# Loading chunk 0 whole behind a contiguous x block, and placing two lo products of a chunk among the next chunk's hi products

**Trace summary.** One profiled execution on the slowest core, in us unless ns is written; L12 is line 12 of the kernel. 1 busy time (PEld: TensorE's weight loads), 2 busy tenths in 40 slices (PEclk: granted clock), 3 DMA queues, 4 the chain that ended last, 5 costly groups with the idle time before them and its releaser, 6 DMA issues.

```text
span 736.4 us, 9157 instructions
## 1 busy us (share of the span) xinstructions
PE 726.6 (99%) x3296; PEld 601.4 (82%) x3296; DVE 581.4 (79%) x723; ACT 511.4 (69%) x1304; POOL 18.6 (3%) x15
## 2 busy tenths in 40 slices
PE   8999999999999999999999999999999999999996
PEld 5788888888888888888888888888888888888885
DVE  5898987563735478888786778997898988999996
ACT  5888985744726364666474547998989888877872
POOL 1122300000000000000000000000000000000000
PEclk9999999999999999999999999999999999999999
DMA  8999995565545446777656459999989999999991
GB/s 341 426 425 422 427 406 198 191 220 216 191 163 193 149 168 229 261 267 271 219 181 249 157 216 389 382 384 387 369 327 384 369 360 379 391 373 357 356 363 31
DMA packets 35532, 217.02 MB, mean 295 GB/s; under 512 B 3616, under 2 KB 8480, under 8 KB 9760
## 3 DMA queue, kind: packets, MB, share of 16 engines
q1 hardware_dynamic: 35072, 215.79, 77.1%
q10 hardware_dynamic: 416, 0.66, 0.3%
HBM read 214.34 MB, written 2.10 MB: 294 GB/s over the span
## 4 chain that ended last, share of the span: by engine, by line
PE 96%; DMA 2%; DVE 1%; SPq 0%; ACT 0%; issue 0%; DVEq 0%
PE accA L688 14%; PE accA L678 14%; PE accA L683 14%; PE accB L678 12%; PE accB L683 12%; PE accB L688 12%; PE accC L688 6%; PE accC L678 6%; PE accC L683 6%; PE nat L711 3%; DMA raw<-in_adjT_b 2%; DVE lo L457 0%; PE nat L718 0%; SPq L283 0%; SPq L286 0%; ACT hi L332 0%
## 5 line engine op out<-in xcount | busy, mean ns | idle before, releaser
L457 DVE TENSOR_TENSOR lo<-raw,hi 128x2048 fp32r<-128x2048 f32 (+2 forms) x236 | 463.7, 1989 | 102.0 <-ACT hi L326 90.2
L326 ACT ACTIVATE hi<-raw 128x512 fp32r<-128x512 f32 x512 | 315.6, 623 | 76.5 <-DMA raw<-in_adjT_b 48.3
L678 PE MATMUL accA<-hi,x_hi 128*128 128x512 f32 x448 | 175.6, 392 | 2.2 <-ACT hi L332 2.2
L683 PE MATMUL accA<-hi,x_lo 128*128 128x512 f32 x448 | 174.4, 389 | 0.0
L688 PE MATMUL accA<-lo,x_hi 128*128 128x512 f32 x448 | 120.6, 390 | 0.0
L678 PEld LDWEIGHTS accA<-hi,x_hi 128*128 128x128 f32 x448 | 84.1, 188 | 19.8 <-DVE x_lo L465 2.6
L678 PE MATMUL accB<-hi,v_hi 128*128 128x512 f32 x256 | 100.1, 391 | 0.0
L683 PE MATMUL accB<-hi,v_lo 128*128 128x512 f32 x256 | 99.6, 389 | 0.0
L688 PEld LDWEIGHTS accA<-lo,x_hi 128*128 128x128 f32 x448 | 83.9, 188 | 18.2 <-DVE lo L457 0.8
L683 PEld LDWEIGHTS accA<-hi,x_lo 128*128 128x128 f32 x448 | 84.1, 188 | 17.0
L326 ACT ACTIVATION_READ_ACCUMULATOR hi<-raw 128x1 f32 x512 | 97.7, 191 | 0.0
(11 more groups left out here) (81 smaller groups left out, 467.8 us busy)
## 6 DMA issues: line engine op xcount, KB each, us to landing
raw<-in_adjT_b SPq DMA_DIRECT2D x137, 1024.0 KB, 6.3
raw<-in_adj_b SPq DMA_DIRECT2D x64, 1024.0 KB, 6.6
rows<-in_x_t SPq DMA_DIRECT2D x8, 256.0 KB, 10.7
out<-rows SPq DMA_DIRECT2D x7, 256.0 KB, 7.7
raw<-in_adjT_b ACTq DMA_DIRECT2D x1, 512.0 KB, 5.8
raw<-in_adjT_b SPq DMA_DIRECT2D x1, 512.0 KB, 6.6
out<-rows SPq DMA_DIRECT2D x1, 128.0 KB, 1.8
out<-rows ACTq DMA_DIRECT2D x1, 128.0 KB, 1.8
```

Of the source, the lines that this page charges most:

```text
L326: nc.scalar.activation(hi[slot][:, t], raw[slot][:, t], ACT.Copy, accum_out=to[:, TPB * K + t, C:C + 1]).then_inc(s_hi, 1)
L457: nc.vector.tensor_tensor(lo[slot][:, at], raw[slot][:, at], hi[slot][:, at], ALU.subtract).then_inc(s_lo, 1)
L678: nc.tensor.matmul(acc, r_hi[:, TPB * K + t], h[:, t], start=(first and t == 0), stop=False)
L683: nc.tensor.matmul(acc, r_lo[:, TPB * K + t], h[:, t], start=False, stop=False)
```

**Starting point.**

| what | before |
|---|---|
| time, median of 3 runs | 738.47 us (738.29 to 738.8) |
| time of the profiled execution | 738.25 us |
| span of the profiled execution | 736.4 us |
| TensorE matmul busy | 726.6 us, 99% of the span |
| VectorE busy | 581.4 us, 79% |
| ScalarE busy | 511.4 us, 69% |
| TensorE's share of the chain that ended last | 96% |
| granted clock, 0 to 20 us and 20 to 90 us | 1.00 and 1.00 |
| moved by DMA, 0 to 10, 10 to 20, 20 to 40 us | 270, 426, 424 GB/s |
| x block 0 seen by VectorE | 6.45 us |
| issue to landing of chunk 0's halves | 6.6 us (sync queue), 5.8 us (ScalarE's queue) |

**Reference program.**

```python
xw = x @ weight
scale = jnp.sum(d_list * filt * d_list, axis=0)
x = _layernorm(x + adj @ (scale[:, None] * (adj @ xw)) + bias)

A_norm  = adj   / adj.sum(axis=1, keepdims=True)      # 1 where the sum is not positive
AT_norm = adj.T / adj.T.sum(axis=1, keepdims=True)    # 1 where the sum is not positive
x = _layernorm(x + A_norm @ x @ W_in + AT_norm @ x @ W_out)
```

**Change tried.** Chunk 0 comes as one load on the sync queue, behind block 0 of `x`; its two semaphores go away. Each block of `x` is stored in device memory as 2 KB in one piece for each partition, where before it was four pieces of 512 bytes. The 16 warm-up matmuls become 13. In the first 32 chunks the lo products of tiles 2 and 3 of a chunk come behind the hi products of tiles 0 and 1 of the next one (not for chunk 0, whose lo products keep their places, and chunk 31, which ends with all of its own).

```diff
-WARM = 16
+WARM = 13
...
-        landings[slot] += 16 if n else 0
+        landings[slot] += 16
...
-        s_piece = [sem(f"first_chunk_half_loaded{h}") for h in range(2)]
...
-        def load_half(queue, h):
-
-            J, I = chunks[0]
-            at = slice(2 * h, 2 * h + 2)
-            queue.dma_start(raw[0][:, at], adjT_b[J, I, :, at]).then_inc(s_piece[h], 16)
...
-                sp.dma_start(rows[:, block_of(b)], x_t[:, block_of(b)]).then_inc(s_x[b], 16)
+                sp.dma_start(rows[:, block_of(b)], x_b[b]).then_inc(s_x[b], 16)
...
-                if n == 0:
-                    load_half(sp, 0)
-                else:
-                    load(n)
+                load(n)
...
-                if n:
-                    act.wait_ge(s_raw[slot], landed[n])
+                act.wait_ge(s_raw[slot], landed[n])
...
-                        if n == 0:
-                            act.wait_ge(s_piece[t // 2], 16)
...
-            load_half(nc.scalar, 1)
...
             def product(acc, r_hi, r_lo, K, n, first, last):
...
                 for t in range(TPB):
-                    by_hi(t)
-                    if early and t:
-                        by_lo(t - 1)
-                for t in range(TPB - 1 if early else 0, TPB):
-                    mm = by_lo(t)
+                    by_hi(acc, r_hi, r_lo, K, n, t, first)
+                for t in range(TPB):
+                    mm = by_lo(acc, r_hi, K, n, t, last)
                 return mm
+
+            def lead_hi(n, t):
+                J, I = chunks[n]
+                by_hi(z_acc[I], x_hi, x_lo, J, n, t, J == 0)
+
+            def lead_lo(n, t):
+
+                J, I = chunks[n]
+                mm = by_lo(z_acc[I], x_hi, J, n, t, n == last1[I])
+                if t == TPB - 1:
+                    mm.then_inc(s_rel, 1)
+
+            def lead_product(n):
+
+                for t in range(TPB):
+                    lead_hi(n, t)
+                    if n == 0 and t:
+                        lead_lo(n, t - 1)
+                    if n >= 2 and t < 2:
+                        lead_lo(n - 1, t + 2)
+                for t in range(TPB - 1 if n == 0 else 0, TPB if n in (0, LEAD * NB - 1) else 2):
+                    lead_lo(n, t)
...
-        "x_t": x.reshape(NT, P, F).transpose(1, 0, 2),
+        "x_b": x.reshape(NB, TPB, P, F).transpose(0, 2, 1, 3),
```

More of the change, by code:

```diff
@@ L18, with graph_kernel @@
 LINE = 4 * BLK
-WARM = 16
+WARM = 13
 LEAD = 4
-def graph_kernel(nc, x_t, adj_b, adjT_b, coef_t, W0, bias, W_in, W_out, ident_d, out):
+def graph_kernel(nc, x_b, adj_b, adjT_b, coef_t, W0, bias, W_in, W_out, ident_d, out):
     NB = adj_b.shape[0]
@@ L670, in _ @@
         def _(pe):
-            def product(acc, r_hi, r_lo, K, n, first, last):
[L673 to L691, removed]
-                for t in range(TPB):
-                    by_hi(t)
-                    if early and t:
-                        by_lo(t - 1)
-                for t in range(TPB - 1 if early else 0, TPB):
-                    mm = by_lo(t)
-                return mm
@@ new lines, in by_hi @@
+            def by_hi(acc, r_hi, r_lo, K, n, t, first):
+                h = hi[slot_of[n]]
+                if t == 0 or hi_at[n][t] > hi_at[n][t - 1]:
+                    pe.wait_ge(s_hi, hi_at[n][t])
+                nc.tensor.matmul(acc, r_hi[:, TPB * K + t], h[:, t], start=(first and t == 0), stop=False)
+                if n == 0 and t == 0:
+                    pe.wait_ge(s_x0, 2)
+                elif n in x_from and t == 0:
+                    pe.wait_ge(s_xlo, K)
+                nc.tensor.matmul(acc, r_lo[:, TPB * K + t], h[:, t], start=False, stop=False)
@@ new lines, in by_lo @@
+            def by_lo(acc, r_hi, K, n, t, last):
+                if t == 0 or lo_at[n][t] > lo_at[n][t - 1]:
+                    pe.wait_ge(s_lo, lo_at[n][t])
+                return nc.tensor.matmul(acc, r_hi[:, TPB * K + t], lo[slot_of[n]][:, t], start=False,
+                                        stop=(last and t == TPB - 1))
+            def product(acc, r_hi, r_lo, K, n, first, last):
+                for t in range(TPB):
+                    by_hi(acc, r_hi, r_lo, K, n, t, first)
+                for t in range(TPB):
+                    mm = by_lo(acc, r_hi, K, n, t, last)
+                return mm
@@ L764, in _ @@
                     pe.wait_ge(s_xhi, J)
[L765 to L774, removed]
+                if I < LEAD:
+                    lead_product(n)
+                else:
+                    first = J == (I + 1) % NB
+                    if first:
+                        pe.wait_ge(s_tz, I - 1 if I - 2 >= LEAD else I % 2 + 1)
+                    mm = product(z_acc[I], x_hi, x_lo, J, n, first, n == last1[I])
+                    if J > I:
+                        mm.then_inc(s_rel, 1)
+                    elif J == I:
+                        mm.then_inc(s_z1, 1)
+                    elif n not in HELD:
+                        o_first(n).then_inc(s_rel, 1)
                 if n in turn1:
```

**Estimate beforehand.** The prediction took the kernel to be bound by TensorE, its chain from about 20 us almost only products. Sum: 738.47 - 0.88 - 0.4 = 737.2 us, 8 times in 10 between 736.3 and 738.2.

**Effect.** About level: a run takes 0.23% less time than it did.

| what | before | after |
|---|---|---|
| time, median of 13 runs each | 738.54 us (738.29 to 738.99) | 736.84 us (736.62 to 737.0) |
| ratio, 95% interval | | 0.9977, 0.997 to 0.9984 |
| time of the profiled execution | 738.25 us | 736.94 us |
| span of the profiled execution | 736.4 us | 735.1 us |
| chunk 0 seen by ScalarE | 7.79 us | 6.24 us |

The kernel is faster by 1.70 us, 0.23%. The two profiled executions are 1.31 us apart; that of before lies at the low end of its range. Numbers from the traces are compared with that 1.31, medians with the 1.70.

What follows compares the result with a forecast made beforehand.

Steps and rivals of the forecast that it cites:

- waits on lo: Lo products of the second and fourth chunk lost 0.31 and 0.38 us, another group 0.19; reordering takes 0.88 us off.
- earlier loads: At the start, chunk 0 may come in earlier: 0.4 us estimated, with 0.4 later to 1.2 earlier possible.
- loads were already back to back, so splitting bought little: At the start, one queue carries the same bytes as the split loads; no size given.
- Larger contiguous pieces of x: At the start, these, with no second queue between, may bring chunk 0 in earlier; 0.4 us estimated.
- The way to slower: Before the first product, TensorE rests 2.8 us instead of 2.2, may lose its clock: 2.72 us, 740.3 in all; slower 0.05.

**Why the prediction was right in its range and wrong in its terms.**

**The direction and the range were right, the sum by luck.** Forecast were 737.2 us, between 736.3 and 738.2, and a gain of 1.3 us; measured were 736.84 and 1.70. A gain over 0.2% was given 37 chances in 100 and no such gain 58; it came out at 0.23%, with an interval of 0.16 to 0.30% that has the 0.2% inside. The sum took 0.88 us off for waits on lo and 0.4 for earlier loads. The two terms of the sum were both mis-sized, in opposite directions.

**The main cause is the start.** With the new loads (chunk 0 whole on one queue, behind block 0 of `x` in the new layout) and the old product order the kernel took 736.96 us, 1.56 us less than before; with the new order and the old loads 738.18, 0.34 less. The prediction put 0.4 us on the loads, and this is the term that it had too small, by 1.16 us. It reasoned that "loads were already back to back, so splitting bought little". They were back to back, but not at full rate: over the first 3 us the kernel before moved some 100 to 300 GB/s, against about 425 from then on, and the new one is near 425 within half a microsecond. Chunk 0 thus came 1.55 us earlier. With the loads alone it came 1.67 us earlier (6.12 us), and the profiled execution was 1.25 us shorter, so most of the lead was left at the end, not all. The prediction had the numbers for this at hand, 270 GB/s over the first 10 us against 426 over the next, and did not ask why.

**Both parts of the new load count.** With the old layout of `x` put back the kernel took 737.87 us, 1.03 more than the changed one; with the second queue put back, 737.55, 0.71 more. Chunk 0 was seen at 7.24 and 7.15 us in their traces, against 6.24 in the changed kernel and 7.79 in that of before; the two losses, 1.00 and 0.91, do not add up to the 1.55 of both together. The reasoning that a split over two queues "bought little" was too kind to it: it cost. The Trainium skill, page "DMA: Bandwidth & Descriptors", section "Rules for kernel authors", says that spreading loads over issuing engines "Doesn't help", since they share the same 16 engines; the run with two queues agrees and shows a loss besides.

The prediction hoped for "Larger contiguous pieces of x". The pieces are not larger: block 0 came in 128 packets of 2 KB with either layout. They lie one behind the other in device memory where they were 16 KB apart, and that alone was worth the 1.03 us. Between later chunks the layout made hardly any difference: a block of x delayed the next chunk by 0.6 us in the old one (3.07 instead of 2.46 us between chunks) and by 0.5 in the new one (3.05 instead of 2.51). What makes spread pieces and a second queue dear only at the start stays open.

**The lo waits went, and their gain did not come.** The lo products multiply the rest that VectorE writes, and wait for it. The prediction said: "Putting two lo products behind the next chunk's first hi products gives VectorE about 1 us more, which covers each: 0.88 us off": the first half is right, the lo groups that took 1.38 and 1.45 us are gone from the trace. The failed step is that the waits would be saved. The same order asks for the next chunk's hi two products sooner, and TensorE waited for hi instead: 0.26 us at chunk 3 and 0.63 at chunk 8, together 0.89. On top of the new loads the order was worth 0.12 us (736.96 to 736.84), on top of the old ones 0.34, and neither is clear of the intervals. On the new loads chunk 8 was seen at 28.69 us with the new order and at 28.61 with the old one, against 29.91 in the kernel before, and at about 102 us TensorE was 1.35 and 1.25 us ahead of the kernel before. Either order waited there for the same landing, the one on hi and the other on lo.

**What the order ran into is the landing of the chunks.** With 0.5 MB of x (two of its blocks, another block standing in for them in the first product) moved behind the first 32 chunks, in the new order with 16 warm-ups, the waits on hi vanished and the kernel took 736.12 us, 0.72 less than the changed one (0.57 less than with 16 warm-ups alone). Even then the new order was only 0.27 us ahead of the old one with the same move (736.39, with 13 warm-up matmuls), since moving x also took away the old order's wait at chunk 8. With 13 in the new order too, the quicker level of its times was 735.96, 0.43 ahead. So the landings explain the waits on hi, and no arrangement that was run gave the order the 0.88 us.

**The way to slower did not come here.** The prediction feared that thirteen warm-ups would end 0.6 us sooner than sixteen, and that TensorE would rest 2.8 us and lose its clock. The first step of this failed: in the changed kernel's trace the 13 warm-ups ran 0.43 us apart throughout and ended at 6.81 us, 0.41 later than the sixteen of the kernel before, and only 0.22 us before the first product. None of its 13 runs was over 737.0 us. With 16 instead of 13 it took 736.69, so their number is no part of the gain. The fear has one case on record: where x was moved away with 13 warm-ups, 6 of 11 runs were some 1.6 to 2.3 us slower than the others, and the trace of one of them shows the first eight products at half pace after a rest of 1.89 us. For the other five there is no trace, and in four of them the mean granted clock was no lower than in the quick runs.

**What to carry to other kernels.**

Look at the transfer rate in the first slices of a kernel apart from the rest: a first load that moves at half rate is a loss that for the most part (1.25 of 1.67 us with the loads alone) stands at the end where the compute engine hardly rests afterwards, and one load on one queue, behind a block of `x` that lies in one stretch of device memory, was the quickest way to start here. Read the size of the pieces from the packet counts before it is named as a cause. Before a wait is counted as saved by reordering, look up when the next operand lands that the new order asks for sooner; a wait that goes away on one operand often stands again on the other. A sum that comes out right may have two wrong terms, and running each half of a change alone shows it.

**What was not expected of the hardware.**

- Two queues that share the start were slower than one: with x contiguous and chunk 0 on two queues, one slice of 0.175 us went down to 12 GB/s, and the first product came 0.9 us later than with one queue (7.92 against 7.02).
- The same kernel start differs from execution to execution: with the same first loads, chunk 0 was seen at 6.12 to 6.87 us in six traces.
- In every kernel whose chunks were in their usual place but one (the old layout of x, where chunk 3 came late instead), chunk 8 came 1.1 us or more later than the pace of its neighbours. In the kernels before and after, the DMA view shows one packet of an instruction queue there, 16 KB and 0.5% of sixteen engines over 12 us, that is 0.96 us of one engine. That this packet makes the chunk late was not isolated, and the exception speaks against it as the whole cause: there chunk 3 came 1.0 us late (4.06 us after chunk 2 instead of 3.07) with no such packet from 12 to 17 us, and the packet stood between 28 and 30 us, where no chunk came more than 0.3 us late.
- A rest of 1.89 us was followed by products at half pace in one trace; one of 1.81 us (two queues again, 13 warm-ups) and one of 2.16 us (the kernel before, 16 warm-ups) were not. The length of the rest alone does not tell.
- The granted clock does not show every half pace: in the changed kernel it reads 1.00 both from 1.2 to 6 us, where the warm-ups stand 0.43 us apart, and from 7 to 20 us, where the products stand 0.23 apart.
